# A chain of four small networks on one core: a PSUM bank for each tile of the first pair, a new order of the loads, and x's first half rounded on VectorE

### Which function is being tuned?

```python
def lora(x, expert_ids, Wa, Wb):            # Wa: [E, r, din], Wb: [E, dout, r]
    low = einsum('bsd,brd->bsr', x, Wa[expert_ids])
    return 2.0 * einsum('bsr,bor->bso', low, Wb[expert_ids])

# x is 8 x 256 x 256, F = 1024, rank 16 common + 16 of an expert
h  = x @ wi.T + 2.0 * (x @ common_wi_a.T) @ common_wi_b.T + lora(x, ids, experts_wi_a, experts_wi_b)
h  = relu(h)
o  = h @ wo.T + 2.0 * (h @ common_wo_a.T) @ common_wo_b.T + lora(h, ids, experts_wo_a, experts_wo_b)
x1 = x + o
g  = gelu(x1 @ fc1_w.T + fc1_b)
y  = concat([g @ fc2_w.T + fc2_b, g @ experts_w[idx].T + experts_b[idx]], axis=-1)
out = x1 + y
```

### Which lines change?

For the first pair each of the eight tiles has a bank of its own, and `low` goes to `ps_a[1]`, tile 7's bank, for every pair. The first two tiles are made by `a_first`. The loads have another order, and only the index and wi's first eighth are issued by ScalarE. VectorE rounds x's first half, ScalarE wi's first eighth. The lists of units of all engines have another order over the whole kernel; the diff shows their beginnings and the last part of TensorE's. The number of products is the same, and `warm_up` is unchanged.

```diff
         def a_bank(p, i):
-            return (ps_c + ps_d)[i - 2] if p == 0 and 2 <= i < 6 else ps_a[i % 2]
-
-        def low_bank(p):
-            return ps_b if p == 0 else ps_a[1]
+            return ([ps_w, ps_b] + ps_c + ps_d + ps_a)[i] if p == 0 else ps_a[i % 2]
+
+        low_bank = ps_a[1]
...
             load_first_x(0)
-            load_first_wi(0)
             load_first_x(1)
-            load_first_wi(1)
+            load_first_wi()
             load_wi(1)
+            load_wi(2)
             load_first_factors()
+            load_wi(3)
+            load_ab2(0)
             load_wo(0)
             load_wo(1)
             load_a1(1)
+            load_ab2(1)
+            load_b1(2)
+            load_x(1)
             load_wo(2)
-            load_b1(2)
-            load_biases()
-            load_f2(2)
             load_wo(3)
-            load_x(1)
             load_fc1()
...
+            def a_first(c):
+                def tiles(t, v, start=False):
+                    for o in range(FJ):
+                        w = slice((c * FJ + o) * P, (c * FJ + o + 1) * P)
+                        pe.matmul(a_bank(0, o)[:, :], t[:, 0, w], v[:, c, :], start=start, stop=False,
+                                  skip_group_check=True)
+
+                pe.wait_ge(x_rounded, c + 1)
+                pe.wait_ge(first_wi_rounded[c], 1)
+                tiles(wi_hi, x_hi, c == 0)
+                pe.wait_ge(first_wi_ready, c + 1)
+                tiles(wi_lo, x_hi)
+                pe.wait_ge(x_ready, c + 1)
+                tiles(wi_hi, x_lo)
+
             def a_half(p, i, c):
                 j, o = i // FJ, i % FJ
                 if c == 0:
-                    if p == 0 and i >= 6:
-                        pe.wait_ge(h_ready, i - 5)
-                    elif p:
+                    if p:
                         pe.wait_ge(h_ready, FC * p + i - 1)
-                    if i == 1 and p:
+                    if i == (1 if p else FC - 1):
                         pe.wait_ge(low_ready, p + 1)
...
             warm_up()
-            a_half(0, 0, 0)
-            a_half(0, 1, 0)
-            a_half(0, 0, 1)
-            a_half(0, 1, 1)
+            a_first(0)
+            a_first(1)
             a_base(0, 2)
             unit_low(0)
             a_base(0, 3)
...
             unit_b0(5)
+            unit_low(1)
             unit_b0(6)
+            a_base(1, 0)
             unit_b0(7)
-            unit_low(1)
-            a_base(1, 0)
...
+            load_first_wi()          # ScalarE's list from here
             load_idx()
             load_table()
-            round_x(0, 0)
-            load_wi(2)
-            load_wi(3)
+            round_first_wi(0)
             round_x(0, 1)
-            round_first_wi()
+            round_first_wi(1)
             round_wi(1)
             round_wi(2)
             round_a1(0)
-            round_wi(3)
             round_b1(0)
             round_low(0)
             round_b1(1)
+            round_wi(3)
             round_a2(0)
-            round_a2(1)
             relu(0, 0)
...
             clear()                  # VectorE's list from here
-            round_first_wi()
+            round_first_x()
+            lo_first_wi(0)
             lo_x(0, 0)
-            lo_first_wi(0)
             lo_x(0, 1)
             lo_first_wi(1)
             lo_wi(1)
             lo_wi(2)
             lo_a1(0)
-            lo_wi(3)
             lo_b1(0)
             lo_low(0)
             lo_b1(1)
+            lo_wi(3)
+            lo_a2(0)
             lo_h(0, 0)
```

More of the change, by code:

```diff
@@ L188, in load_first_x, with load_first_wi, of_first, load_ab2 @@
                 sp.dma_start(x_raw[:, 0, c, :], x[0, :, c * T2:(c + 1) * T2]).then_inc(in_x[c], 16)
-            def load_first_wi(c):
-                sp.dma_start(first_wi_raw(c), first_wi(wi, c)).then_inc(in_first_wi[c], 16)
+            def load_first_wi():
+                sp.dma_start(first_wi_raw(1), first_wi(wi, 1)).then_inc(in_first_wi[1], 16)
             def load_wi(j):
                 sp.dma_start(raw[:, j * FJ * D:(j + 1) * FJ * D], wi[:, j, :]).then_inc(in_wi[j - 1], 16)
+            first_rows = []
+            def of_first(table, u):
+                return table[bass.ds(first_rows[u], 1), :, :].rearrange("a p n -> (a p) n")
             def load_first_factors():
                 sp.wait_ge(in_idx, 16)
-                rows = [row0(u) for u in range(2)]
-                def of(table, u):
-                    return table[bass.ds(rows[u], 1), :, :].rearrange("a p n -> (a p) n")
+                first_rows.extend(row0(u) for u in range(2))
                 for u in range(2):
[L204 to L208, removed]
+                    sp.dma_start(a1_raw[:, 0, u, :], of_first(a1_table, u)).then_inc(in_a1[0], 16)
+                sp.dma_start(b1_raw[:, :], of_first(b1_table, 0)).then_inc(in_b1, 16)
+                sp.dma_start(expert_raw[:, 0:F], of_first(b1_table, 1)).then_inc(in_b1_second, 16)
+            def load_ab2(u):
+                sp.dma_start(ab2_raw(u), of_first(ab2_table, u)).then_inc(in_ab2[u], 16)
             def load_a1(p):
@@ L315, in _ @@
             load_b1(7)
+            load_expert(2)
             load_f2(6)
-            load_f2(7)
+            store(0, 0)
+            store(0, 1)
+            load_expert(3)
             store(1, 0)
             store(1, 1)
-            load_expert(3)
+            load_f2(7)
             store(2, 0)
@@ L359, in a_half @@
                           skip_group_check=True)
-                if p == i == 0:
-                    pe.wait_ge(first_wi_ready, c + 1)
-                if p == 0 and j and o == c == 0:
+                if p == 0 and o == c == 0:
                     pe.wait_ge(wi_ready, j)
@@ L561, in _ @@
+            a_experts(1, 3)
+            a_base(1, 4)
+            fold(2, 0)
+            a_experts(1, 4)
+            a_base(1, 5)
             unit_c(0, 0)
             unit_c(0, 1)
-            a_experts(1, 3)
-            fold(2, 2)
-            unit_b(2, 0)
+            fold(2, 1)
+            a_experts(1, 5)
+            a_base(1, 6)
             unit_c(0, 2)
-            a_base(1, 4)
-            a_base(1, 5)
+            a_base(1, 7)
             unit_c(0, 3)
             unit_d0(0, 0)
-            fold(2, 3)
@@ L611, in _ @@
+            a_base(2, 3)
+            a_experts(2, 2)
+            a_experts(2, 3)
             unit_b(3, 3)
             fold(4, 0)
-            a_base(2, 2)
-            a_base(2, 3)
+            a_base(2, 4)
+            a_base(2, 5)
+            a_experts(2, 4)
+            unit_d1(0, 7)
             fold(4, 1)
-            a_experts(2, 2)
-            a_experts(2, 3)
-            unit_d0(0, 7)
+            a_experts(2, 5)
             unit_c(1, 0)
@@ L621, in _ @@
             unit_c(1, 2)
+            a_base(2, 6)
+            a_base(2, 7)
+            fold(4, 2)
+            a_experts(2, 6)
+            unit_d1(1, 0)
+            a_experts(2, 7)
+            unit_b(4, 0)
+            fold(4, 3)
+            unit_d1(1, 1)
             unit_c(1, 3)
             unit_d0(1, 0)
-            unit_d0(1, 1)
             unit_c(1, 4)
             unit_c(1, 5)
[L627 to L630, removed]
+            unit_d0(1, 1)
             unit_d0(1, 2)
-            a_base(2, 4)
-            a_base(2, 5)
+            unit_c(1, 6)
+            unit_d0(1, 3)
+            a_base(3, 0)
             unit_d1(1, 2)
-            fold(4, 3)
             unit_d1(1, 3)
-            a_experts(2, 4)
-            a_experts(2, 5)
-            unit_d1(1, 4)
[L640 to L646, removed]
+            fold(5, 0)
+            unit_low(3)
+            unit_b(4, 1)
+            unit_b(4, 2)
+            fold(5, 1)
+            unit_b(4, 3)
+            unit_d1(1, 4)
             unit_c(1, 7)
-            unit_d0(1, 3)
+            a_base(3, 1)
             unit_d0(1, 4)
             unit_d0(1, 5)
[L651 to L654, removed]
             unit_d0(1, 6)
+            a_experts(3, 0)
+            a_experts(3, 1)
             fold(5, 2)
-            unit_b(4, 3)
-            fold(5, 3)
             unit_d1(1, 5)
             unit_d1(1, 6)
+            unit_d1(1, 7)
+            fold(5, 3)
             unit_b(5, 0)
             unit_b(5, 1)
[L663 to L666, removed]
+            unit_b(5, 2)
             fold(6, 0)
-            unit_b(5, 2)
+            unit_b(5, 3)
+            unit_d0(1, 7)
             a_base(3, 2)
@@ L688, in _ @@
             unit_d0(2, 0)
-            fold(7, 0)
             unit_d0(2, 1)
+            a_base(3, 4)
+            unit_d0(2, 2)
+            a_base(3, 5)
+            unit_d0(2, 3)
+            unit_d1(2, 0)
+            unit_d1(2, 1)
+            a_experts(3, 4)
+            a_experts(3, 5)
+            fold(6, 2)
+            unit_b(6, 0)
+            fold(6, 3)
+            unit_d1(2, 2)
             unit_c(2, 4)
+            unit_c(2, 5)
+            unit_c(2, 6)
             a_base(3, 6)
             a_base(3, 7)
-            unit_c(2, 5)
```

(255 more changed lines are left out.)

225 lines of the change are left out of this document (77 added, 148 removed).

### What does the profiler show before the change?

One profiled execution on the slowest core, in us unless ns is written; L12 is line 12 of the kernel. 1 busy time (PEld: TensorE's weight loads), 2 busy tenths in 40 slices (PEclk: granted clock), 3 DMA queues, 4 the chain that ended last, 5 costly groups with the idle time before them and its releaser, 6 DMA issues.

```text
span 210.0 us, 3252 instructions
## 1 busy us (share of the span) xinstructions
PE 205.1 (98%) x1197; PEld 179.4 (85%) x1197; DVE 133.2 (63%) x206; ACT 115.8 (55%) x191; POOL 0.2 (0%) x4
## 2 busy tenths in 40 slices
PE   7998999999999999999999999999999999999994
PEld 2777888888888999988889899998988999988894
DVE  1757896789780786876545886759585656324802
ACT  4578880698570937329627663426494743158700
POOL 0000000000000000000000000000000000000000
PEclk9999999999999999999999999999999999999999
DMA  5988867610000045005550042030021100000202
GB/s 176 269 325 235 311 208 181 217 64 0 0 0 3 0 149 161 0 0 165 143 189 0 2 124 72 0 94 0 5 100 50 55 0 0 0 3 0 101 0 100
DMA packets 8754, 18.37 MB, mean 88 GB/s; under 512 B 2274, under 2 KB 2786, under 8 KB 8610
## 3 DMA queue, kind: packets, MB, share of 16 engines
q1 hardware_dynamic: 8448, 17.64, 27.0%
q10 hardware_dynamic: 290, 0.52, 0.8%
HBM read 16.07 MB, written 2.10 MB: 87 GB/s over the span
## 4 chain that ended last, share of the span: by engine, by line
PE 90%; DMA 3%; DVE 2%; SPq 2%; ACT 1%; issue 1%
PE ps_c L331 7%; PE ps_c L332 7%; PE ps_c L333 7%; PE ps_d L332 7%; PE ps_d L331 7%; PE ps_d L333 7%; PE ps_b L332 6%; PE ps_b L331 6%; PE ps_b L333 6%; PE ps_a L354 6%; PE ps_a L358 6%; PE ps_a L364 6%; PE ps_a L378 3%; DMA b_raw<-b_dram 3%; PE ps_w L439 3%; PE ps_w L331 1%
## 5 line engine op out<-in xcount | busy, mean ns | idle before, releaser
L332 PE MATMUL ps_b<-h_lo,w_hi 128*128 128x256 f32 (+1 forms) x104 | 30.3, 292 | 0.0
L331 PE MATMUL ps_b<-h_hi,w_hi 128*128 128x256 f32 (+1 forms) x104 | 30.3, 292 | 0.0
L333 PE MATMUL ps_b<-h_hi,w_lo 128*128 128x256 f32 (+1 forms) x104 | 30.3, 291 | 0.0
L1121 DVE SCALAR_TENSOR_TENSOR w_sum<-ps_w,wo_raw 128x512 f32<-128x512 f32 x24 | 16.5, 686 | 19.3 <-PE ps_w L439 19.2
L819 ACT ACTIVATE h_hi<-ps_a 128x512 fp32r<-128x512 f32 x28 | 15.6, 590 | 23.2 <-PE ps_a L378 23.2
L828 ACT ACTIVATE g_full<-ps_c,bias_sb 128x512 f32<-128x512 f32 x32 | 21.9, 684 | 11.0 <-PE ps_c L333 10.1
L1138 DVE TENSOR_TENSOR g_lo<-g_full,g_hi 128x512 fp32r<-128x512 f32 x28 | 19.1, 688 | 12.4 <-ACT g_hi L838 12.2
L1132 DVE SCALAR_TENSOR_TENSOR h_lo<-ps_a,h_hi 128x512 fp32r<-128x512 f32 x28 | 18.6, 684 | 12.0 <-ACT h_hi L819 12.0
L332 PE MATMUL ps_d<-g_lo,fc_hi 128*128 128x256 f32 (+1 forms) x80 | 25.7, 321 | 0.0
L331 PE MATMUL ps_d<-g_hi,fc_hi 128*128 128x256 f32 (+1 forms) x80 | 25.7, 321 | 0.0
L333 PE MATMUL ps_d<-g_hi,fc_lo 128*128 128x256 f32 (+1 forms) x80 | 25.6, 320 | 0.0
(11 more groups left out here) (132 smaller groups left out, 378.5 us busy)
## 6 DMA issues: line engine op xcount, KB each, us to landing
b_raw<-b_dram SPq DMA_DIRECT2D x7, 512.0 KB, 3.6
f_raw<-f_dram SPq DMA_DIRECT2D x6, 480.0 KB, 4.6
expert_raw<-experts_in_dram SPq DMA_DIRECT2D x8, 256.5 KB, 2.9
x_raw<-x_dram SPq DMA_DIRECT2D x8, 256.0 KB, 4.1
out_dram<-x SPq DMA_DIRECT2D x7, 256.0 KB, 2.1
wo_raw<-wo_dram SPq DMA_DIRECT2D x4, 256.0 KB, 6.7
raw<-fc_dram SPq DMA_DIRECT2D x1, 1024.0 KB, 8.6
raw<-fc_dram SPq DMA_DIRECT2D x1, 768.0 KB, 6.0
```

The source lines that it names most:

```text
L331: pe.matmul(acc, w[0], v[0], start=start, stop=False, skip_group_check=True)
L332: pe.matmul(acc, w[0], v[1], start=False, stop=False, skip_group_check=True)
L333: return pe.matmul(acc, w[1], v[0], start=False, stop=stop, skip_group_check=True)
L1121: dve.scalar_tensor_tensor(out=w_sum[:, n % 2, :], in0=ps_w[:, :], scalar=ALPHA, in1=wo_raw[:, j, :], op0=ALU.mult, op1=ALU.add).then_inc( ...
```

### How fast was the old version?

| | |
|---|---|
| time, median of 3 runs (lowest to highest) | 212.05 us (211.94 to 212.28) |
| the profiled execution's own time; its span | 211.72 us; 210.0 us |
| TensorE busy | 205.1 us (98% of the span) |
| VectorE, ScalarE busy | 133.2 us (63%), 115.8 us (55%) |
| granted clock of TensorE | 1.00 throughout |
| chain that ended last | PE 90%, DMA 3%, DVE 2%, SPq 2%, ACT 1%, issue 1% |

### What happened to the run time?

The kernel now needs 0.77% less time.

The changed kernel took 210.01 us in the median of 6 runs (209.93 to 210.45), the kernel before 211.99 us over the 6 runs beside them (210.96 to 212.28). The ratio is 0.9923, with a 95% interval from 0.9899 to 0.9948. In a later session the changed kernel took 209.89 us (209.86 to 209.95) against 211.78 us (211.13 to 212.51): 0.9909, from 0.9883 to 0.9935. The gain is thus 1.9 to 2.0 us by the medians. The scatter shrank with it: the executions of the changed kernel lie within 0.52 us in the first session and 0.09 us in the later one, those of the kernel before within 1.3 and 1.4 us.

What follows compares the result with a forecast made beforehand. The prediction took one chain before 21 us as the bound, so its sum was the last gate, b1's, plus the bank: 0.9 + 0.4 and a little, 1.5 us off 212.05, giving 210.5 us, range 209.4 to 211.7.

Steps and rivals of the forecast that it cites:

- the banks' term: Ahead of tile 6: banks of their own remove the wait for h_lo, which costs 0.4 us with the bubble around it.
- the gate of b1: At the first b1 products: b1 lands near 11 instead of 11.83, so TensorE goes on near 15.25, 0.9 us earlier.
- Nothing is to be won behind 21 us: From about 21 us on TensorE has no gap; with unchanged products the rewritten lists can gain nothing there, only lose.
- The path to a slower time: After 21 us, loads now issued later hold TensorE, say 2.3 us against 1.5 won: 212.9; slower by over 0.2%: chance 0.09.
- With x and wi rounded side by side: At the start: rounding done perhaps at 4.1, warm-up holds TensorE until about 4.85, first product 0.4 us before 5.24.
- The waits in the first tiles and for wi's second quarter go: First tiles: most of the 0.5 us waits for the rests go; wi's second quarter: its wait, about 0.3 us, goes too.
- TensorE then waits for a1: At the low unit, due by 9.0: a1 is rounded late, TensorE waits and is only some 0.4 us ahead after it.

Runs made afterwards that it cites:

- The kernel with the old start: Changed kernel with wi's first eighth again loaded by SyncE between x's halves, ScalarE rounding x's first half, VectorE the eighth: 210.67 us, ratio 0.9933.

### Why was the prediction right, and where a step of it failed?

The forecast was 210.5 us, with a range from 209.4 to 211.7; measured were 210.01 and 209.89 us against 211.99 and 211.78 before. The direction, the place and the banks' term held. The sum was about 0.5 us short, one step failed, and another came out by luck.

The main cause of the outcome is that the low-rank factors b1 reach ScalarE earlier, since wi's third and fourth quarters no longer run on a second queue beside them. Before, b1 was taken at 11.83 us and TensorE went on at 16.16; in two profiled executions of the changed kernel, of 210.45 and 209.88 us, it was taken at 10.32 and 9.96, its last rest was ready at 14.60 and 14.23, and TensorE came there at 15.37 and 14.80 without a wait. Putting the two quarters back on ScalarE's queue in the changed kernel, and nothing else, brought b1 to 12.83 and the time to 212.02 us, 2.1 us above the changed kernel beside it by the medians and 1.7 by the means. The new load order alone in the old kernel was worth 0.95 us by the medians (ratio 0.9944, 0.9924 to 0.9965). The order alone doesn't bring b1 as far forward: in four traces of kernels that have it, but have wi's first eighth on SyncE's queue, b1 was taken at 10.65 to 11.95. The earliest b1 was seen only with the new order and the second queue for the first eighth together.

The two traces of the changed kernel can be added up against the trace before, and the sums are those between the times of the same executions. TensorE reaches the first b1 product 0.15 us later (15.37) or 0.42 us earlier (14.80) than before (15.22). From there to tile 6 it is 1.43 us instead of 2.74, or 1.31 less: 0.82 of the gate of b1, the rest of the banks. From tile 6 to the first product of the second layer another 0.11 goes. That makes 1.27 and 1.84 us, and the executions took 210.45 and 209.88 us against 211.72.

Point by point:

- *Nothing is to be won behind 21 us, as TensorE has no gap there.* Right. The span less the start of the second layer is 188.6 or 188.7 us in all nine traces, with the old lists and with the new ones. The path to a slower time, new gaps behind 21 us, did not come.
- *With x and wi rounded side by side, the first product starts 0.4 us earlier, when the warm-up ends.* This is the step that failed. It starts at 5.46 and 5.41 us, 0.2 us later than before (5.24). What it waits for, now as before, is wi's first eighth: on a queue of its own it was taken at 4.90 and 4.85 us, no earlier than before (4.80), and x's first half came late as well, at 4.72 and 4.67 instead of 3.40. With the eighth back on SyncE's queue, between the halves of x, x is taken at 3.37, the eighth at 4.25, and the first product starts at 4.82. The Trainium skill, "DMA: Bandwidth & Descriptors", section "Queues, rings and completion order", says that a DMA engine takes turns between the queues that it has work for, packet by packet; the late x agrees with that in direction, and so does b1's delay when the quarters run beside it. The 1.35 us by which x is late is more than such turns would cost: 128 KB are about 0.5 us (an estimate from the 263 GB/s that the 210.45 us execution moved at 3 to 4 us). x's second half also follows directly behind the first there, and no run separates the two.
- *The waits in the first tiles and for wi's second quarter go.* Right for the second quarter: before, a weight load waited 0.43 us there and the two products beside it lost about 0.3; this does not occur. For the first tiles it depends on the execution: in the changed kernel's 210.45 us execution the starts are 0.57, 0.42 and 0.43 us apart until 6.88, in the other 0.32, 0.24 and 0.23.
- *TensorE then waits for a1, and is only some 0.4 us ahead after it.* In the changed kernel a1 is taken at 7.83 and 7.81 and not waited for. The lead of 0.42 us in one of its traces is luck, as neither the early start nor the wait for a1 came; in the other there is none. The wait is real elsewhere: in the three kernels that have the new loads and banks but wi's first eighth on SyncE's queue, a1 is taken at 9.39 to 9.83, and TensorE waits 0.7 to 0.9 us for it. So the second queue for the first eighth costs 0.6 us at the first product (5.41 against 4.82) and saves more behind it: with it moved back alone the time was 210.60 us (209.66 to 211.62, seven executions) instead of 209.89 (209.86 to 209.95, six).
- *The gate of b1 opens 0.9 us earlier, at 15.25, and the time is this last gate plus the bank.* Direction right, size short: b1 came 1.5 and 1.9 us earlier instead of 0.8, the gate opened at 14.60 and 14.23, and it stopped being the limit, which is then when TensorE gets there. This is the mis-sized term of the sum. The 0.94 us between the first b1 product and the next (15.22 to 16.16 before) are gone altogether, less the 0.12 that are its pace. The 0.9 us for 256 KB at 264 GB/s are 1.0 when worked out, too little to matter.
- *Banks of their own are worth 0.4 us.* Right. With the banks alone the stretch from the opened gate to tile 6 fell from 1.80 to 1.42 us, and the time by 0.55 us (ratio 0.9971, 0.9947 to 0.9995).

By the medians the parts add up too: the loads and the banks together in the old kernel took 1.33 us off, the second queue for the first eighth another 0.7. That they meet the measured 2.0 so well is in part luck. They rest on six or seven executions that scatter by 1.4 to 2.0 us, and by the means the first part is 1.5 us. What is shown is that the early a1 goes with that queue; why it does is open.

### What carries over to other kernels?

Find the point behind which every version takes the same time, here the first product of the second layer, and read each version by where it reaches that point; an edit that moves work behind it can then be left out of the sum. At the start of a kernel that fills TensorE, the order in which loads land is the schedule: a load that nothing waits for yet, issued on another queue, can hold back the one that is waited for, here b1 from 9.96 to 12.83 us. A queue of its own need not bring a load earlier either: wi's first eighth, the first load of all on its queue, was taken at 4.90 us, against 4.80 before. And where landings scatter, one profiled execution may be the slowest of its kernel, so take the size from the medians and only the mechanism from the trace.

### What did the runs show of the hardware?

One load of 128 KB, moved from between the two first loads of one queue to a second queue, changed when all the first loads landed. DMA rates of the changed kernel's execution of 209.88 us; columns: stretch, its length, busy time (instructions) of TensorE, of its weight loads, VectorE, ScalarE and GpSimd, granted clock, DMA share, GB/s:

```profile
3.00:4.00 1.00, 1.00 (x4) 0.35 (x3) 0.00 (x0) 0.23 (x2) 0.00 (x0) 1.00 0.83 232
4.00:5.00 1.00, 1.00 (x3) 0.10 (x1) 0.33 (x1) 0.15 (x1) 0.00 (x0) 1.00 1.05 389
5.00:6.00 1.00, 0.60 (x4) 0.53 (x4) 0.80 (x3) 0.85 (x3) 0.00 (x0) 1.00 0.94 354
6.00:7.00 1.00, 1.00 (x6) 0.69 (x5) 1.00 (x3) 0.96 (x3) 0.00 (x0) 1.00 0.42 137
```

From 4 to 6 us it moves 389 and 354 GB/s, and falls to 137 at 6 to 7 us; a1, issued at 5.53, is taken by 7.81. The kernel that differs only in the first eighth's queue has 248 and 312 in those two stretches and 229 at 6 to 7 us, with a1 issued half a microsecond earlier, at 5.05, and taken 1.6 us later. Two queues are not simply faster: up to 4 us the three traces with the eighth on a second queue moved 456 to 472 KB and the six others 487 to 576, and up to 7 us the two kernels of this paragraph moved 1343 and 1365. What changed is the order and the time in which the loads landed, and no run here tells why. The Trainium skill, "DMA: Bandwidth & Descriptors", section "Queues, rings and completion order", has both queues served by the same engines; the nearly equal sums up to 7 us agree.

With both queues the changed kernel is steady (0.52 us over six executions, 0.09 over six others), and with one it isn't (2.0 us over seven). The second queue alone doesn't make it so, as the kernel that has it too but the quarters on ScalarE's queue scatters over 2.2 us. In the steady kernel TensorE waits for nothing behind its first product, so that a landing somewhat later would cost nothing; that this is the reason is not shown.

TensorE's first products have two paces. The granted clock is given as 1.00 in every stretch, the warm-up included, yet warm-up products of 512 columns start 0.43 us apart, and so do three products of the changed kernel's 210.45 us execution after it, 6.03 to 6.88; in its 209.88 us execution the distance is 0.23 to 0.24 from 5.73 to 6.20. The kernel with the old start has the 0.43 as well, from 5.46 to 6.32. The Trainium skill, "TensorE: Matmul & The Clock Gate", section "Wait — 56ns, not 53.3ns?", gives 426.7 ns for 512 columns at 1.2 GHz; the 0.43 agrees. By that the two executions differ in how soon the 2.4 GHz level came, and nearly all of the 0.6 us between the starts of their second layers (20.02 and 19.45) is there by 8.95 and 8.36, where both begin tile 2. Whether the change bears on it is open. The kernel before has starts 0.34 and 0.33 us apart at that place, but 0.33 also behind its stall at 17.96, so they show no level.
